# Local attention over a looked-up context: totals on GpSimd, last pair in halves, sixth residual on VectorE, more dummy matmuls

**Profile.** How to read it: one execution, slowest core, us unless ns; L and a number is a source line. 1 busy time by engine, 2 the same in 40 slices (tenths; PEclk the granted TensorE clock), 3 DMA queues, 4 the chain that set the end, 5 groups by cost and what they waited for, 6 DMA issues and landing times. The chain is left out here.

```text
span 63.0 us, 1005 instructions
## 1 busy us (share of the span) xinstructions
PE 56.3 (89%) x283; PEld 44.2 (70%) x283; DVE 49.5 (79%) x60; ACT 30.4 (48%) x89; POOL 39.9 (63%) x68
## 2 busy tenths in 40 slices
PE   3999998999999989779969999999999998999900
PEld 2663776878886858468848879688787967588700
DVE  3241726999979999999999999998999979933220
ACT  0945562067899790290287538853309090226100
POOL 5700239019865133069999999899999367999700
PEclk9999999999999999999999999999999999999999
DMA  0597999999999300000000000400003600002794
GB/s 0 103 343 224 256 300 349 362 382 372 354 349 358 138 10 0 0 0 0 0 0 0 0 0 0 165 1 5 10 0 120 213 0 0 5 0 90 248 338 157
DMA packets 7254, 8.27 MB, mean 131 GB/s; under 512 B 704, under 2 KB 6096, under 8 KB 7248
## 3 DMA queue, kind: packets, MB, share of 16 engines
q1 hardware_dynamic: 6784, 7.90, 37.9%
q10 hardware_dynamic: 464, 0.31, 1.5%
HBM read 6.11 MB, written 2.10 MB: 130 GB/s over the span
## 5 line engine op out<-in xcount | busy, mean ns | idle before, releaser
L928 PE MATMUL ps_qy<-wq,xt 128*128 128x256 f32 x60 | 14.5, 383 | 0.9 <-ACT q L419 0.6
L642 DVE TENSOR_REDUCE score<-prod 128x96 f32<-128x1536 f32 x8 | 13.9, 1732 | 0.1
L928 PEld LDWEIGHTS ps_qy<-wq,xt 128*128 128x128 f32 x60 | 11.1, 189 | 3.0 <-issue 1.7
L666 DVE TENSOR_TENSOR wv<-ps_v,weight_n 128x1536 f32<-128x1536 f32 (+1 forms) x8 | 12.3, 1533 | 0.1
L626 DVE TENSOR_TENSOR prod<-ps_k,q 128x1536 f32<-128x1536 f32 x7 | 12.2, 1738 | 0.1
L981 PE MATMUL ps_qy<-wo,o_t 128*128 128x256 f32 x48 | 11.6, 384 | 0.4 <-ACT y_sb L429 0.3
L981 PEld LDWEIGHTS ps_qy<-wo,o_t 128*128 128x128 f32 x48 | 8.7, 190 | 2.2 <-ACT o_t L424 0.9
L906 PE MATMUL ps_k<-table,onehot 128*128 128x512 f32 (+1 forms) x34 | 8.8, 377 | 0.4 <-DVE prod L626 0.3
L813 POOL TENSOR_TENSOR xs<-xs,y_sb 128x512 f32<-128x512 f32 x6 | 7.5, 1276 | 0.1
L906 PE MATMUL ps_v<-table,onehot 128*128 128x512 f32 (+1 forms) x28 | 6.9, 367 | 0.7 <-DVE wv L666 0.7
L419 ACT ACTIVATE q<-ps_qy 128x512 f32<-128x512 f32 x7 | 4.2, 593 | 5.8 <-PE ps_qy L928 5.8
(11 more groups left out here) (80 smaller groups left out, 70.1 us busy)
## 6 DMA issues: line engine op xcount, KB each, us to landing
xs<-x SPq DMA_DIRECT2D x4, 512.0 KB, 10.3
xt<-x_t SPq DMA_DIRECT2D x3, 512.0 KB, 8.8
y<-xs SPq DMA_DIRECT2D x6, 256.0 KB, 2.1
wkv<-wkv_t SPq DMA_DIRECT2D x2, 256.0 KB, 5.8
xt<-x_t SPq DMA_DIRECT2D x2, 256.0 KB, 4.2
index_all<-index_row SPq DMA_DIRECT2D x1, 512.0 KB, 8.3
wq<-wq_t SPq DMA_DIRECT2D x1, 256.0 KB, 3.2
index_all<-index_row SPq DMA_DIRECT2D x1, 256.0 KB, 5.7
```

The lines of the kernel that those rows point to most:

```text
L642: nc.vector.tensor_reduce(score[:, p % 2], prod[:].rearrange("p (n d) -> p n d", d=HD), AX_X, ALU.add).then_inc(scored, 1)
L666: return nc.vector.tensor_tensor(wv[:, p % 2, at].rearrange("p (n d) -> p n d", d=HD), values_bank(p)[:, at].rearrange("p (n d) -> p n d", ...
L928: last = nc.tensor.matmul(to, xt[:, c, at + a * P:at + (a + 1) * P], wq[:, c], start=c == 0, stop=c == C - 1)
```

**Old kernel.**

- median of 3 runs: 66.01 us (65.28 to 66.89)
- profiled execution: 64.79 us, span 63.0 us
- busy in the span: TensorE / its weight loads: 56.3 / 44.2 us
- VectorE / ScalarE / GpSimd: 49.5 / 30.4 / 39.9 us
- busy from 30 to 50 us: VectorE, TensorE, GpSimd, ScalarE: 19.8, 19.3, 18.3, 10.4 us
- granted TensorE clock over the span: 1.00

**Computes.**

```python
def rmsnorm(x, gamma):
    return x * jax.lax.rsqrt(jnp.mean(x * x, -1, keepdims=True) + EPS_RMS) * gamma
q = split(rmsnorm(x_tokens, gamma_q) @ Wq.T)
kn = rmsnorm(ctx, gamma_kv)
k = split(kn @ Wk.T)
v = split(kn @ Wv.T)
mask = (jnp.abs(ctx_pos - ctx_index_per_token[:, :, None]) <= 1)[:, None]
scores = jnp.einsum('bhqd,bhkd->bhqk', q, k) / math.sqrt(hd)
w = jnp.where(mask, jnp.square(jax.nn.relu(scores)), 0.0)
denom = jnp.maximum(w.sum(-1, keepdims=True), EPS_DEN)
out = jnp.einsum('bhqk,bhkd->bhqd', w / denom, v)
return x_tokens + out.transpose(0, 2, 1, 3).reshape(B, T, D) @ Wo.T
```

**Change tried.**

- GpSimd takes `sum_weights` for pairs 0 to 6, as two additions; its `add_eps` calls move ahead, and the one-hot of the last 1024 tokens is made in two halves.
- The last pair is scored, totalled, bounded, inverted and normalised by tile, between the two halves of pair 6.
- The sixth residual (pair 5) is added by VectorE straight from PSUM, ahead of the last weighting; its copy on ScalarE and its addition on GpSimd are gone.
- Lists are reordered: on VectorE `weigh_pair` comes earlier, on ScalarE all squares come earlier, on TensorE picks and projections change places, and the last half is turned before the second late projection.
- A fourth query buffer; the squares' scratch goes over the key weights.
- At the start TensorE transposes the reach before it projects the keys, its dummy matmuls go from 11 + 3 to 11 + 2 + 3 narrow ones and 2 half-width ones before the shift, the sum of squares gets 64 columns in place of 1, and VectorE reads the branch value before it splits the rows.

```diff
-    Q_HELD = 3
+    Q_HELD = 4
     TURNED_THRICE = (LAST - 2, LAST)
     REACH = 16
     FIRST = 2 * PAIR
     EARLY = 4 * PAIR
+    MIDDLE = 6 * PAIR
     with ExitStack() as stack:
         def sb(name, shape, dt=F32):
...
-        x_sq = sb("x_sq", [P, D])
+        x_sq = wkv[:, 0, 0:D]
...
-        key_sums = ps_t[0:ROW, 1, 0:1]
+        key_sums = ps_t[0:ROW, 1, 0:HALF]
...
-                  ps_v[:, BANK:BANK + D].rearrange("p (c t) -> p c t", c=C), ps_t[:, :, P:2 * P]]
+                  ps_v[:, BANK:BANK + D].rearrange("p (c t) -> p c t", c=C), ps_v[:, D:2 * D].rearrange("p (c t) -> p c t", c=C)]
...
+            def store_fifth():
+                at = slice(2 * (LAST - 2), 2 * (LAST - 1))
+                sp.wait_ge(fifth_finished, 1)
+                sp.dma_start(y_tiles[:, at], xs[:, at]).then_inc(stored, 16)
+            for p in range(LAST - 4):
+                store(p)
+            store_fifth()
+            for p in range(LAST - 4, LAST - 2):
                 store(p)
             store_late(2)
-            store(LAST - 2)
             store_late(3)
...
+            def weigh_last(a):
+                at = slice(a * NH // 2, (a + 1) * NH // 2)
+                act.wait_ge(late_scored, a + 1)
+                act.wait_ge(weighed, LAST)
+                nc.scalar.activation(positive[:, at], score[:, LAST % 2, at], ACT.Relu).then_inc(late_clipped, 1)
+                act.wait_ge(late_clipped, a + 1)
+                act.wait_ge(normalised, LAST - 1)
+                nc.scalar.activation(weight[:, LAST % 2, at], positive[:, at], ACT.Square).then_inc(late_weighed, 1)
...
             copy_q(1)
+            squares(0)
             weigh(0)
-            squares(0)
+            squares(1)
             copy_q(2)
             round_rows(1, rescale, v_table, 0)
             nc.scalar.activation(scaled_v, centre[1], ACT.Copy, scale=rescale[:]).then_inc(scaled_v_ready, 1)
-            squares(1)
             weigh(1)
             copy_q(3)
             squares(2)
...
             weigh(2)
             squares(3)
             copy_q(4)
+            squares(4)
+            squares(5)
             copy_q(5)
             weigh(3)
-            squares(4)
+            squares(6)
+            copy_q(6)
             copy_turned(0)
-            copy_q(6)
-            weigh(4)
-            squares(5)
+            squares(7)
             copy_q(7)
             copy_turned(1)
+            weigh(4)
             copy_y(0)
+            copy_turned(2)
+            copy_y(1)
             weigh(5)
-            copy_turned(2)
-            squares(6)
-            copy_y(1)
-            squares(7)
+            copy_turned(3)
             copy_y(2)
-            copy_turned(3)
+            weigh(6)
             copy_turned(4)
-            weigh(6)
             copy_y(3)
-            weigh(7)
             copy_turned(5)
+            weigh_last(0)
             copy_y(4)
...
+            weigh_last(1)
             copy_turned_late(0)
             copy_turned_late(1)
-            copy_y(5)
             copy_turned_late(2)
             copy_turned_late(3)
...
-            invert_norm(rescale, 0)
             dve.wait_ge(reach_part_turned, 1)
             nc.vector.tensor_reduce(reach_max[:], turned_reach, AX_X, ALU.max).then_inc(max_ready, 1)
             dve.wait_ge(max_ready, 1)
             nc.vector.tensor_scalar(beyond[:], reach_max[:], float(HALF // 2), None, ALU.is_gt).then_inc(beyond_ready, 1)
+            invert_norm(rescale, 0)
+            dve.wait_ge(beyond_ready, 1)
+            is_beyond = dve.value_load(beyond[0:1, 0:1], min_val=0, max_val=1)
...
+            def sum_heads_last(a):
+                dve.wait_ge(multiplied, PAIRS)
+                dve.wait_ge(clipped, LAST - 1)
+                at = slice(a * NH // 2, (a + 1) * NH // 2)
+                nc.vector.tensor_reduce(score[:, LAST % 2, at], prod[:, a * ND:(a + 1) * ND].rearrange("p (n d) -> p n d", d=HD),
+                                        AX_X, ALU.add).then_inc(late_scored, 1)
+            def sum_weights_last(a):
+                dve.wait_ge(late_weighed, a + 1)
+                dve.wait_ge(bounded, 2 * LAST)
+                at = slice(a * NH // 2, (a + 1) * NH // 2)
+                nc.vector.tensor_reduce(total[:, a * HEADS:(a + 1) * HEADS],
+                                        weight[:, LAST % 2, at].rearrange("p (j h) -> p h j", j=NEIGHBOURS), AX_X,
+                                        ALU.add).then_inc(late_totalled, 1)
+            def invert_last(a):
+                dve.wait_ge(late_bounded, a + 1)
+                dve.wait_ge(normalised, LAST)
+                at = slice(a * HEADS, (a + 1) * HEADS)
+                nc.vector.reciprocal(inverse[:, at], total_b[:, at]).then_inc(late_inverted, 1)
...
-                dve.wait_ge(normalised, p + 1)
+                if p == LAST:
+                    dve.wait_ge(late_normalised, first + 1)
+                else:
+                    dve.wait_ge(normalised, p + 1)
...
+            def finish_fifth():
+                dve.wait_ge(y_ready, LAST - 1)
+                at = slice(2 * (LAST - 2), 2 * (LAST - 1))
+                nc.vector.tensor_tensor(xs[:, at], xs[:, at], ps_qy[:], ALU.add).then_inc(fifth_finished, 1)
...
             sum_heads(0)
             multiply_keys(1)
-            sum_weights(0)
             sum_heads(1)
             invert_total(0)
             multiply_keys(2)
-            sum_weights(1)
             sum_heads(2)
             invert_total(1)
             multiply_keys(3)
-            sum_weights(2)
-            sum_heads(3)
             weigh_pair(0)
             invert_total(2)
+            sum_heads(3)
+            weigh_pair(1)
             multiply_keys(4)
-            sum_weights(3)
-            weigh_pair(1)
+            weigh_pair(2)
+            invert_total(3)
             sum_heads(4)
-            invert_total(3)
-            weigh_pair(2)
-            sum_weights(4)
+            weigh_pair(3)
             multiply_keys(5)
             invert_total(4)
             sum_heads(5)
-            weigh_pair(3)
+            weigh_pair(4)
             multiply_keys(6)
-            sum_weights(5)
-            weigh_pair(4)
             invert_total(5)
             sum_heads(6)
             weigh_pair(5)
             multiply_keys(7)
-            sum_weights(6)
-            sum_heads(7)
             invert_total(6)
-            sum_weights(7)
+            sum_heads_last(0)
             weigh_late(6, 0)
-            invert_total(7)
+            sum_weights_last(0)
+            sum_heads_last(1)
+            invert_last(0)
             weigh_late(6, 1)
+            sum_weights_last(1)
             weigh_late(7, 0)
+            invert_last(1)
+            finish_fifth()
             weigh_late(7, 1)
...
-            pool.wait_ge(in_index_rest, 16)
-            nc.gpsimd.tensor_scalar(onehot[:, EARLY:T], index_all[:, EARLY:T], key[:, 0:1], None,
-                                    ALU.is_equal).then_inc(onehot_rest_ready, 1)
+            def spot_keys(first, end):
+                nc.gpsimd.tensor_scalar(onehot[:, first:end], index_all[:, first:end], key[:, 0:1], None,
+                                        ALU.is_equal).then_inc(onehot_rest_ready, 1)
...
+            def sum_weights(p):
+                pool.wait_ge(weighed, p + 1)
+                wait_for(pool, bounded, 2 * p)
+                w = weight[:, p % 2].rearrange("p (a j h) -> p a j h", a=2, j=NEIGHBOURS)
+                to = total[:].rearrange("p (a h) -> p a h", a=2)
+                nc.gpsimd.tensor_tensor(to, w[:, :, 0], w[:, :, 1], ALU.add).then_inc(half_totalled, 1)
+                pool.wait_ge(half_totalled, p + 1)
+                nc.gpsimd.tensor_tensor(to, to, w[:, :, 2], ALU.add).then_inc(totalled, 1)
...
+            def bound_last(a):
+                pool.wait_ge(late_totalled, a + 1)
+                pool.wait_ge(eps_added, PAIRS)
+                pool.wait_ge(inverted, LAST)
+                at = slice(a * HEADS, (a + 1) * HEADS)
+                nc.gpsimd.tensor_scalar(total_b[:, at], total[:, at], bound_eps[:, 2 * LAST + a:2 * LAST + a + 1], None,
+                                        ALU.max).then_inc(late_bounded, 1)
+            def normalise_last(a):
+                pool.wait_ge(late_inverted, a + 1)
+                pool.wait_ge(v_weighed, LAST - 1)
+                at = slice(a * NH // 2, (a + 1) * NH // 2)
+                nc.gpsimd.tensor_tensor(weight_n[:, LAST % 2, at].rearrange("p (j h) -> p j h", j=NEIGHBOURS),
+                                        weight[:, LAST % 2, at].rearrange("p (j h) -> p j h", j=NEIGHBOURS),
+                                        inverse[:, a * HEADS:(a + 1) * HEADS].unsqueeze(1).to_broadcast([P, NEIGHBOURS, HEADS]),
+                                        ALU.mult).then_inc(late_normalised, 1)
...
-            bound_pair(0)
-            normalise(0)
+            add_eps(0)
+            sum_weights(0)
+            bound_total(0)
```

(123 more changed lines are left out.)

**After the run.** Run time went down by 5.3%.

The changed kernel takes 62.1 us, median of ten runs (61.63 to 62.93), and the kernel before 66.28 us in ten runs beside it (65.09 to 67.19): ratio 0.947, 95% interval 0.940 to 0.954. In a later comparison the ratio was 0.946 (0.935 to 0.956). By the ratio the gain is 3.5 us, by the two medians 4.2 us.

What follows compares the result with a forecast made beforehand. VectorE was taken as the bound from about 10 us until the last pair; -2.5 +0.6 +0.7 +0.3 -0.4 = -1.3 us, rounded to -1.4 for a less crowded last store, gave 64.6 us, range 63.3 to 65.9.

Steps and rivals of the forecast that it cites:

- the halved last pair: Last pair on VectorE: scoring half hides a 0.40 us wait; the halved reduction starts pair 6's weighting some 0.8 us sooner.
- the price of GpSimd: GpSimd's added additions, some 0.55 us a pair: 0.7 us of new waits before reciprocals, 0.3 us where first weighting precedes values.
- What bounds the kernel: VectorE bounds the kernel from about 10 us until the last pair.
- the strongest way to a slower kernel: GpSimd as new bound: additions nearer 0.4 us stall VectorE about 0.8 us a pair, ending at 67.5 us; slower 0.08.
- the hidden wait: VectorE's 0.40 us wait before its total in the last pair, hidden by scoring half the pair during other work.
- the halved reduction: Last pair on VectorE: the halved reduction lets the weighting of pair 6 start some 0.8 us sooner.
- The totals: Moving seven totals reductions off VectorE, where the next instruction starts 0.17 us behind each, frees 1.2 us.
- The tail: After pair 6's first weighting: small instructions, sixth residual and earlier last turn give back 0.6 us; TensorE's 5.7 us keeps or grows.
- The start: Kernel start: transpose off the key path, branch value read earlier, idle time and slow first projection; 0.4 us gained for both.

**Why the prediction was right in direction and too small.**

The main cause of the gain that could be isolated is the halved last pair: its scoring, total, reciprocal and normalising are done for one tile of 128 tokens at a time, between the two halves of the pair before. With it alone made whole again the kernel took 63.83 us in place of 62.3, and the ratio to the kernel before rose from 0.946 to 0.970: 1.5 us of the 3.5. The step of the forecast that failed is the price of GpSimd: I had charged 1.0 us of new waits, and one wait of 0.19 us came. That is 0.8 us of the miss; the halved pair was taken too small as well, and 1.2 us of the gain don't show in the profiles at all.

The forecast, stretch by stretch, beside one profile of each kernel (us):

| stretch | forecast | measured |
|---|---|---|
| to the first product | -0.4 | +0.2 |
| from there to the first half weighting (pair 6) | -2.5 + 1.0 = -1.5 | -3.0 |
| from there to the last residual | +0.6 | +0.9 |
| behind it | -0.1 | -0.4 |
| sum | -1.4 | -2.3 |

- **What bounds the kernel: right.** I took VectorE as the bound up to the last pair. It is busy 20.0 of 20 us between 30 and 50 us after the change, and the time from its first product to the first half weighting fell by 2.98 us (41.46 to 38.48).
- **GpSimd as the price: wrong, and the largest miss.** I had charged 0.7 us of waits before the reciprocals, 0.3 us before the values, and named GpSimd as the strongest way to a slower kernel. No reciprocal waited for it in either profile of the changed kernel, and the first weighting stood 0.19 us before its values, which come from TensorE. The additions took 250 and 253 ns, as assumed. GpSimd was busy 18.3 of 20 us between 30 and 50 us before and after alike: the changed lists put other work there, and its added work went into the stretch from 16 to 30 us, where it had been busy 7.1 of 14 us and was then busy 12.7. I had read its share as a limit and had not laid the new list beside the moment at which each total is wanted. The totals were bounded 0.4 to 1.3 us ahead of their reciprocals, so the room is there but not wide.
- **The halved last pair: too small.** I took 0.40 us for the hidden wait and 0.8 us for the halved reduction. It measured 1.58 us from the first product on. From the last product to the first half weighting alone the kernel with the pair whole needs 4.51 us and the changed kernel 2.74 us: 0.85 us of the difference is the halved reduction, 0.40 us the wait, 0.32 us the full total that also stands ahead of that weighting, and the other 0.2 us are wider distances behind the product and the reciprocal. On the way to the last residual 0.36 us come back (9.48 against 9.12 us with the pair whole).
- **The totals: too large.** Seven times 0.17 us made 1.2 us. With the seven totals back on VectorE the stretch to the first half weighting grew by 0.58 us; the ratio (0.9465 beside 0.9455) shows no loss, but couldn't show one of that size. Four of the totals, behind a weighting, did cost 0.16 to 0.19 us each. A total that stood between a product and the reduction that reads it cost almost nothing: before, product, total and reduction started at 13.86, 15.54 and 15.71 us, so product to reduction took 1.85 us; without the total it takes 1.80 us (14.04 to 15.84), though a product followed by a reciprocal takes 1.66 us (45.88 to 47.54). The product lasts 1.76 us, and the reduction starts 0.04 us behind its end. The Trainium skill, VectorE: DVE Perf Modes, section "The DRAIN you can't avoid", describes a flush behind every operation, in which the next one doesn't start until the pipe is empty, and adds that one that isn't held starts earlier; these starts agree for the dependent neighbours, and show a shorter distance for independent ones.
- **The tail: the size was near, for another reason.** I gave back 0.6 us for the residual and for the last half being turned earlier; the stretch from the first half weighting to the last residual grew by 0.92 us (8.56 to 9.48), and 0.4 us came back behind the last residual, of which I had counted 0.1. TensorE's tail, from the first late turn to the last residual, kept its length: 54.26 to 59.98 us before, 52.40 to 58.10 us after. The growth lies ahead of it, and there TensorE no longer waits for GpSimd's sum, which was done 0.66 us earlier (51.01 + 0.73 us), but works through its own picks and projection up to the turn. So behind the first half weighting TensorE's list now holds the tail back.
- **The start: no gain in these profiles, and its worth is open.** I gave it 0.4 us; the first product came at 10.14 us in place of 9.96. Other profiles show what the old start can do: the first product at 10.78 us with the old start in the changed kernel and at 11.76 us in the old kernel with the index wait moved, where four matmuls of a query projection took 1.91 us in place of 1.03 us, against 9.66 to 10.33 us in all seven profiles with the new start. The wait for the last index load is a second gate. With the new start alone in the old kernel the first reciprocal stood 1.94 us behind it in one trace; with that wait put back in the changed kernel it stood 1.25 us. In the old kernel the new start alone gained 0.7 us by the medians (66.45 beside 67.14 us, with no interval on record), the moved index wait alone nothing (67.27 beside 67.0 us), and both together have a ratio of 0.990 (0.978 to 1.002): 0.7 us, which can't be told from zero.

Summed by the traces, the 2.98 us up to the first half weighting are 1.58 us from the halves, 0.58 us from the totals and 0.8 us that are left over. Of these 0.5 us are two waits of reciprocals (0.32 and 0.18 us) that are gone; the rest, with the new wait of 0.19 us against it, is put down to the order of the lists and was not tested by itself. The 2.3 us of the profiles leave 1.2 us of the 3.5 open. The kernel before was profiled in an execution of 64.79 us, 1.2 us under the median of 66.01 us from which the forecast was taken off, and its other executions were not profiled. The pair of gates at the start may hold some of it; that is not shown.

Which part of the new start keeps the pace is open: with the dummy matmuls alone the clock still fell, with the early transpose and branch value too it did in none of seven profiles, and the latter two alone were not tried. Nor were the sixth residual on VectorE, the fourth query buffer and the new order of the lists tried alone.

**What to carry to other kernels.**

A full engine isn't a limit by its share alone: lay its new instruction list beside the moment at which each result is wanted. Here GpSimd, busy 18.3 of 20 us, took on seven totals and made no one wait, while splitting the last tile pair's chain between other work paid 1.5 us. An instruction between two dependent neighbours can be nearly free, and the same instruction elsewhere cost 0.17 us, so count it by the distance between starts at its own place. Set a trace's own time beside the median before pricing from it: 1.2 us of distance here were as much as most terms of the sum. And where two waits stand behind each other, as the first product and the index load did, removing one can hand its time to the other in the trace; try them together, and judge by the timed runs.

**What the runs showed of the hardware.**

TensorE ran the first query projection at half pace in three of the four profiles without the whole new start. In two of them the granted clock shows it. With the old start in the changed kernel TensorE had been at full pace, had idled 0.31 us for the key weights and 0.35 us for ScalarE, and then the granted clock fell to 0.50 from about 8 to 11 us:

```profile
4.90 1.08 PE L972 MATMUL ps_k<-wkv,cx_g 128*66 128x256 f32 x4 [0.31 <-DMA wkv<-wkv_t]
...
6.92 1.23 PE L983 MATMUL ps_v<-rows,shift 66*128 66x256 f32 x6 [0.35 <-ACT rows L383]
7.94 1.91 PE L1021 MATMUL ps_qy<-wq,xt 128*128 128x256 f32 x4
```

With the new dummies alone in the old kernel it fell alike, behind one idle time of 0.47 us. In the third, the old kernel with the index wait moved, the record shows a granted clock of 1.00 from 0 to 16 us, while four 256-column matmuls took 1.97 us at 4.53 us and 1.91 us at 8.93 and 11.28 us. So the recorded clock alone doesn't show it; the distance of matmuls does. The moment at which the full pace came in also differed between executions of the same new start: the first projection of four matmuls took 1.95, 1.30 and 1.08 us in three profiles. The Trainium skill, TensorE: Matmul & The Clock Gate, section "What's actually happening", says that the low rate is the default and that activity releases it, and that the number of matmuls at the low rate varies from run to run; these rows agree.
